# Global attention: turning the maxima ahead of the values, and another place for the empty unit of the bank ring

## The chip, the cores and the metric
The kernel runs on one core of one Trainium2 chip. The metric is the device time of one execution in microseconds, the median of several runs.

## The reference
`x` is layer-normalised to `xn`. The result is `x`, plus a causal attention on `xn` (4 batches, 1024 positions, 16 heads of 16), plus two layers of local attention with gated MLPs on `xn`. The change lies in the causal attention alone:

```python
qkv = jnp.einsum('bte,fe->btf', query, in_proj_weight).reshape(b, t, 3, H, D)
...
q = q / math.sqrt(D)
scores = jnp.einsum('bhqd,bhkd->bhqk', q, k)
...
scores = jnp.where(causal[None, None], scores, jnp.float32(-jnp.inf))
attn = jax.nn.softmax(scores, axis=-1)
out = jnp.einsum('bhqk,bhkd->bhqd', attn, v)
```

## The kernel before
The 64 units of batch and head are worked in 32 pairs. Scores are computed twice: a first pass (`scores`, into `ps_s`, four banks) from which DVE takes the row maxima, and a second, transposed pass (`scores_t`, into `ps_t`, three banks) with the maxima folded in as extra rows, from which ACT takes the exponentials; `weighted` then multiplies these by the values. Each pass has nine tiles a pair (`TILES2`), so a step of PE goes in ninths: the second pass of this pair, the first pass two pairs ahead, and the values two tiles behind (`LAG = 2`). In between, the maxima of the next pair and the outputs of the pair before are turned by PE, through a bank of `ps_t`, and copied out by ACT. The three banks of `ps_t` are a ring: `units` numbers the 21 places of a pair, a place takes the bank of its number modulo 3, and `free_banks` waits for whoever had that bank last. ACT's order is fixed: the exponentials of a tile, and after the second, third and fifth tiles the copy of the sums, of the maxima and of the turned outputs.

Of the kernel before, what the change touches and what calls it, by code (L numbers as in the profile page):

```python
# [459 lines left out]
def number(i, j):  # L460

    return RING * i + j


def units(kind, n=0):


    shift = 0 if n < 3 else 2 if n < 5 else 3
    return {"tile": (2 * n + shift, 2 * n + 1 + shift), "maxima": (6,), "output": (12,)}[kind]


# [4 lines left out]
def bank_of(kind, n=0, h=0):  # L476

    return units(kind, n)[h] % 3


def taken_last(u, kind, n):


    def exists(u2, kind2):
        return u2 >= 0 and not (kind2 == "output" and u2 == 0) and not (kind2 == "maxima" and u2 == TWOS - 1) \
            or u2 == -1 and kind2 == "maxima"

    mine, found = units(kind, n), []
    for back in (0, -1):
        for kind2, n2 in ENTRIES:  # L490
            for h2, unit in enumerate(units(kind2, n2)):
                at = unit + PER_PAIR * back
                if exists(u + back, kind2) and at < mine[0] and any(m % 3 == unit % 3 for m in mine):
                    found.append((at, back, kind2, n2, h2))
    return max(found)[1:] if found else None
# [25 lines left out]
def attend(nc, ctx, tensor, psum, sem, w_qkv, w_o, w_raw, weights_in, q_parts, k_parts, neg_max, attn_out,  # L521
# [42 lines left out]
    def is_last(i, j, n=1):  # L564
        return isinstance(i, int) and number(i, j) >= TWOS - n

    def is_start(i, j, n=1):
        return isinstance(i, int) and number(i, j) < n

    def shifted(i, j, n):  # L570
        return i + (j + n) // RING, (j + n) % RING

    def score_bank(j, k, h):
        return 2 * ((TILES2 * j + k) % 2) + h
# [4 lines left out]
    with nc.Block() as block:  # L579
# [108 lines left out]
        def _(pe):  # L688
            def scores(i, j, k):


                count = TILES2 * number(i, j) + k
                if not isinstance(count, int) or count >= 2:
                    pe.wait_ge(bank_used, 2 * (count - 1))
                for (t, _), k0, n, at in FIRST_PASS[k]:
                    for h in range(2):
                        r = slice(64 * h, 64 * h + ROWS)
                        mm = pe.matmul(ps_s[:, score_bank(j, k, h), at:at + n], qs[j][r, t * P:(t + 1) * P], ks[j][r, k0:k0 + n],  # L698
                                       start=True, stop=True)
                mm.then_inc(s_made, 1)  # L700

            def free_banks(i, j, kind, n=0):


                taken = taken_last(number(i, j) if isinstance(i, int) else number(1, j), kind, n)
                if taken is None:
                    return
                back, kind2, n2, h2 = taken
                u = number(i, j) + back
                if kind2 == "tile":  # L710
                    pe.wait_ge(p_ready, 2 * (TILES2 * u + n2) + h2 + 1)
                elif kind2 == "maxima":
                    pe.wait_ge(max_hi, u + 2)
                else:
                    pe.wait_ge(turned_kept, u)

            def turn_maxima(i, j):
                pe.wait_ge(max_ready, number(i, j) + 1)
                pe.transpose(ps_t[0:2 * KT, bank_of("maxima"), 0:P], minus_max[j % 2][:].rearrange("p h t -> p (h t)"),
                             ident[:]).then_inc(max_turned, 1)  # L720

            def turn_output(i, j):

                pe.wait_ge(sums_ready, number(i, j) + 1)
                for c in range(CT):
                    mm = pe.transpose(ps_t[:, bank_of("output"), c * P:(c + 1) * P], sums[j % 2][:, c * P:(c + 1) * P], ident[:])
                mm.then_inc(out_turned, 1)

            def scores_t(i, j, n):

                free_banks(i, j, "tile", n)
                if n == 0:
                    pe.wait_ge(max_loaded[j], 32 * (i + 1))
                for (kt, _), lo, cols, at in SECOND_PASS[n]:
                    for h in range(2):
                        r = slice(64 * h, 64 * h + ROWS + 2)
                        mm = pe.matmul(ps_t[:, bank_of("tile", n, h), at:at + cols], ks[j][r, kt * P:(kt + 1) * P], qs[j][r, lo:lo + cols],  # L737
                                       start=True, stop=True)
                mm.then_inc(st_made, 1)

            def weighted(i, j, n):

                u = number(i, j)
                if n == 0:
                    pe.wait_ge(v_ready, u + 1)
                    if not is_zero(u):
                        pe.wait_ge(sums_ready, u)
                if n in MASKED:
                    pe.wait_ge(masked, len(MASKED) * u + MASKED.index(n) + 1)
                else:  # L750
                    pe.wait_ge(p_ready, 2 * (TILES2 * u + n + 1))
                for (kt, a), lo, cols, at in SECOND_PASS[n]:
                    for c in range(2):
                        tiles, place = columns_of(kt, a, c)
                        if not tiles:
                            continue
                        first, step_ = at + tiles[0] * P - lo, (tiles[-1] - tiles[0]) * P
                        for h in range(2):
                            g = 2 * c + h
                            held = buffer_of(j, n)[:, h, first:first + step_ + P]  # L760
                            if step_ > P:
                                held = held.rearrange("p (t n) -> p t n", n=P)[:, ::step_ // P, :]
                            mm = pe.matmul(ps_o[g * VW:(g + 1) * VW, place * P:(place + len(tiles)) * P], vs[j][:, h, kt, :],  # L763
                                           held, start=(kt, a) == (0, 0), stop=(kt, a) == ((7, 1), (5, 1))[c])
                mm.then_inc(pv_done, 1)

            def step(i, j):
                if not is_last(i, j, 2):
                    ia, ja = shifted(i, j, 2)
                    pe.wait_ge(loaded[ja], LOADS * (ia + 1))  # L770
                for n in range(TILES2):
                    scores_t(i, j, n)
                    if not is_last(i, j, 2):
                        scores(*shifted(i, j, 2), n)
                    if n >= LAG:
                        weighted(i, j, n - LAG)
                    elif not is_start(i, j):
                        weighted(*shifted(i, j, -1), TILES2 + n - LAG)
                    if n == 2 and not is_last(i, j):
                        free_banks(i, j, "maxima")  # L780
                        turn_maxima(*shifted(i, j, 1))
                    if n == 4 and not is_start(i, j):
                        free_banks(i, j, "output")
                        turn_output(*shifted(i, j, -1))
# [7 lines left out]
            for j in range(RING):  # L792
                step(0, j)
            with pe.Fori(1, TURNS - 1) as i:
                for j in range(RING):
                    step(i, j)
            for j in range(RING):
                step(TURNS - 1, j)
# [1092 lines left out]
```

## Time and profile before

| what | us |
|---|---|
| median of 3 runs | 2037.48 |
| lowest and highest run | 2035.44, 2062.41 |
| the profiled execution's own time | 2043.62 |
| its span in the profile | 2041.8 |
| PE busy (share of the span) | 1811.8 (89%) |
| DVE busy | 1486.3 (73%) |
| ACT busy | 1183.5 (58%) |
| POOL busy | 856.2 (42%) |
| PE transposed scores (L737), idle before | 17.3 |
| PE values (L763), idle before | 6.1 |
| PE first scores (L698), idle before | 20.0 |

PE is TensorE, DVE is VectorE, ACT is ScalarE, POOL is GpSimd. Shares are averages over stages with different limits; the attention's PE work begins at about 140 us and ends at about 607 us. Idle time counts where the engine is the one that the stage waits for.

### The profile page before, as it was taken

How to read it: one execution, taken by the hardware profiler on the slowest of the kernel's cores; microseconds unless marked ns; L12 is line 12 of the kernel's file. 1: busy time of each engine (PE TensorE's matmuls, PEld its weight loads, DVE VectorE, ACT ScalarE, POOL GpSimd, SP SyncE). 2: the span in 40 equal slices, each digit the busy share in tenths (PEclk: the TensorE clock that was granted, in tenths of full speed). 3: DMA queues.
4: the chain of work that ended last, by engine and by line, in shares of the span. 5: the costliest groups of instructions: out<-in, count | busy, mean ns of one | idle time of the engine just before them, and what ended most of it. 6: DMA issues, size and time to landing. Idle time of an engine off the chain costs nothing.

```text
span 2041.8 us, 42242 instructions
## 1 busy us (share of the span) xinstructions
PE 1811.8 (89%) x14144; PEld 1366.7 (67%) x14144; DVE 1486.3 (73%) x4478; ACT 1183.5 (58%) x2748; POOL 856.2 (42%) x863
## 2 busy tenths in 40 slices
PE   6659999999985999999996999789999999869998
PEld 5544444444434777777774888667777777668888
DVE  5447999999926888888885555378888888656554
ACT  3215888888863776776673333357767766723332
POOL 1001333333323555555552444255555555335454
PEclk9875999999967999999998999989999999989999
DMA  5742223333203101100102221121001101033330
GB/s 164 237 177 74 62 62 70 75 75 74 60 28 93 32 25 32 32 30 27 33 22 98 62 63 52 34 65 32 27 30 32 30 26 30 19 96 93 103 94 31
DMA packets 120925, 127.82 MB, mean 63 GB/s; under 512 B 13588, under 2 KB 104488, under 8 KB 120632
## 3 DMA queue, kind: packets, MB, share of 16 engines
q1 hardware_dynamic: 120760, 125.72, 21.0%
q8 instruction: 91, 1.49, 0.3%
q14 instruction: 74, 0.61, 0.1%
HBM read 83.12 MB, written 42.49 MB: 62 GB/s over the span
## 4 chain that ended last, share of the span: by engine, by line
PE 36%; DVE 26%; issue 4%; ACT 2%; DMA 1%; POOL 1%; DVEq 0%; SPq 0%; ACTq 0%; POOLq 0%
DVE plain L1670 9%; PE l_ps_k L403 8%; PE l_ps_s L1420 6%; PE l_ps_o L1332 6%; DVE plain L1680 5%; PE l_ps_s L1309 3%; PE l_ps_o L403 3%; PE l_ps_s L1290 3%; PE l_ps_h L403 3%; DVE plain L1734 2%; DVE plain L1657 2%; DVE rounded L1686 2%; DVE plain L1653 2%; PE l_ps_q L403 2%; DVE plain L1676 1%
## 5 line engine op out<-in xcount | busy, mean ns | idle before, releaser
L813 ACT ACTIVATE prob<-ps_t 128x512 f32<-128x512 f32 x576 | 313.2, 598 | 81.7 <-PE ps_t L737 77.8
L1502 ACT ACTIVATE plain<-plain 128x256 f32<-128x256 f32 x512 | 254.7, 499 | 76.0 <-DVE plain L1670 75.9
L1091 POOL TENSOR_TENSOR plain<-plain 128x512 f32<-128x512 f32 x128 | 131.0, 1044 | 299.4 <-DVE plain L1680 298.8
L403 PE MATMUL l_ps_k<-wqkv_s,rounded 128*128 128x512 f32 x768 | 219.9, 423 | 34.7 <-DVE plain L1657 23.6
L874 DVE CUSTOM_DVE_ANT_0 ps_s<-ps_s,causal 128x512 f32<-128x512 f32 (+3 forms) x512 | 235.1, 521 | 13.9 <-PE ps_s L698 7.1
L595 POOL TENSOR_SCALAR_AFFINE_SELECT prob<-prob 128x256 f32<-128x256 f32 x256 | 99.8, 408 | 310.4 <-ACT prob L813 310.2
L1083 POOL TENSOR_TENSOR plain<-plain 128x512 f32<-128x512 f32 x128 | 160.2, 1272 | 144.7 <-PE l_ps_s L1290 94.0
L763 PE MATMUL ps_o<-prob,vs 128*32 128x256 f32 (+1 forms) x2816 | 197.0, 371 | 6.1 <-ACT sums L820 4.9
L403 PEld LDWEIGHTS l_ps_k<-wqkv_s,rounded 128*128 128x128 f32 x768 | 139.2, 195 | 94.2 <-DVE plain L1657 37.9
L1085 POOL TENSOR_TENSOR plain<-plain,l_minus_half 128x16 f32<-128x16 f32 x64 | 186.4, 2913 | 0.2
L880 DVE TENSOR_REDUCE minus_far<-ps_s 128x1 f32<-128x512 f32 x256 | 164.5, 685 | 28.7 <-PE ps_s L698 25.8
L1320 PE MATMUL l_ps_s<-ident,plain 128*128 128x128 f32 x1024 | 152.8, 281 | 18.8 <-DVE plain L1680 9.1
L737 PE MATMUL ps_t<-qs,ks 50*128 50x512 f32 (+3 forms) x768 | 152.8, 436 | 17.3 <-ACT max_parts L829 16.9
L1680 DVE TENSOR_SCALAR plain<-plain 128x256 f32<-128x256 f32 x512 | 159.8, 354 | 9.1
L1320 PEld LDWEIGHTS l_ps_s<-ident,plain 128*128 128x128 f32 x1024 | 113.6, 141 | 59.8 <-DVE plain L1680 51.5
L698 PE MATMUL ps_s<-ks,qs 48*128 48x512 f32 (+3 forms) x768 | 133.8, 387 | 20.0 <-PEq L159 10.4
L1670 DVE CUSTOM_DVE_ANT_0 plain<-l_ps_s,mask_odd 128x256 f32<-128x256 f32 x256 | 95.4, 420 | 71.7 <-PE l_ps_s L1309 71.7
L1420 PE MATMUL l_ps_s<-w_s,rounded 128*128 128x256 f32 x1088 | 142.9, 286 | 5.2 <-POOL rounded L1111 5.2
L737 PEld LDWEIGHTS ps_t<-qs,ks 50*128 50x128 f32 x768 | 68.4, 195 | 117.4 <-ACT prob L813 88.1
L1420 PEld LDWEIGHTS l_ps_s<-w_s,rounded 128*128 128x128 f32 x1088 | 134.3, 190 | 9.6 <-POOL rounded L1111 7.0
L1512 ACT ACTIVATE plain<-l_ps_s 128x512 f32<-128x512 f32 x256 | 138.3, 593 | 3.7 <-PE l_ps_s L1320 3.4
L1670 DVE CUSTOM_DVE_ANT_0 plain<-l_ps_s,mask_even 128x256 f32<-128x256 f32 x256 | 95.3, 420 | 58.0 <-PE l_ps_s L1309 57.9
(145 smaller groups left out, 3792.0 us busy)
## 6 DMA issues: line engine op xcount, KB each, us to landing
q_parts<-shared SPq DMA_DIRECT2D x32, 256.0 KB
k_parts<-shared SPq DMA_DIRECT2D x32, 256.0 KB
qs<-q_parts SPq DMA_DIRECT2D x64, 128.0 KB, 2.8
ks<-k_parts SPq DMA_DIRECT2D x64, 128.0 KB, 2.9
plain<-layer_in SPq DMA_DIRECT2D x128, 64.0 KB, 1.9
plain<-layer_in SPq DMA_DIRECT2D x64, 128.0 KB, 2.1
layer_mid<-plain SPq DMA_DIRECT2D x64, 128.0 KB, 1.7
plain<-layer_mid SPq DMA_DIRECT2D x32, 256.0 KB, 5.1
```

What stands on the lines that cost most here:

```text
L403: mm = pe.matmul(out, stationary(a, f), moving(b, f), start=n == 0, stop=n == len(steps) - 1)
L737: mm = pe.matmul(ps_t[:, bank_of("tile", n, h), at:at + cols], ks[j][r, kt * P:(kt + 1) * P], qs[j][r, lo:lo + cols], start=True, stop=True)
L763: mm = pe.matmul(ps_o[g * VW:(g + 1) * VW, place * P:(place + len(tiles)) * P], vs[j][:, h, kt, :], held, start=(kt, a) == (0, 0), stop=(k ...
L813: act.activation(buffer_of(j, n)[:, h], ps_t[:, bank_of("tile", n, h)], ACT.Exp).then_inc(p_ready, 1)
L874: ins = dve.tensor_tensor_reduce(made, made, causal[:, CHUNK - n:CHUNK], -1.0, -NEG, ALU.add, ALU.min, minus_max[half][:, h, t:t + 1])
L880: dve.tensor_reduce(minus_far[half][:, h, t - CT:t - CT + 1], ps_s[:, banks[h], :], AX.X, ALU.max, negate=True).then_inc(bank_used, 1)
L1085: pool.tensor_tensor(rnorm, norm2, minus_half[:], ALU.pow).then_inc(r_ready, 1)
L1320: mm = pe.transpose(turned_bank(p)[:, (2 * h2 + s) * P:(2 * h2 + s + 1) * P], prob[p][:, h2, s * P:(s + 1) * P], ident[:])
L1420: mm = pe.matmul(where, hid[:, a, f, rows], w2_s[:, b, f, :], start=f == 0 and n == 0 and not final, stop=f == FT and n == 1)
L1502: ins = act.activation(prob[p][:, h2, :], prob[p][:, h2, :], ACT.Exp, bias=minus_max[:, h:h + 1], scale=-1.0, accum_out=row_sum[:, h:h + 1])
L1670: ins = dve.tensor_tensor_reduce(prob[p][:, h2, :], score_half(p, h2), mask, -1.0, -NEG, ALU.add, ALU.min, minus_max[:, h:h + 1])
L1680: ins = dve.tensor_scalar(prob[p][:, h2, :], prob[p][:, h2, :], row_inv[:, h:h + 1], None, ALU.mult)
```

## The change
In the third ninth of PE's step the maxima are turned ahead of `weighted` instead of behind it. In the ring of banks the unit left empty moves from place 7 (right behind the maxima, place 6) to place 11 (right ahead of the turned outputs, place 12). So the fourth tile takes places 7 and 8 (banks 1 and 2, before: 8 and 9, banks 2 and 0), and the fifth places 9 and 10 (banks 0 and 1, before: 10 and 11, banks 1 and 2). By `taken_last` the waits of `free_banks` become these: the fourth tile waits for the second exponential of the third tile (before: for ACT's copy of the maxima); the turned outputs wait for the first exponential of the fifth tile (before: the second of the fourth). All others stay. ACT, DVE, POOL and SP keep their orders.

```diff
@@ def units(kind, n=0):
-    shift = 0 if n < 3 else 2 if n < 5 else 3
+    shift = 0 if n < 3 else 1 if n < 5 else 3
     return {"tile": (2 * n + shift, 2 * n + 1 + shift), "maxima": (6,), "output": (12,)}[kind]
@@ PE, def step(i, j):
                     scores_t(i, j, n)
                     if not is_last(i, j, 2):
                         scores(*shifted(i, j, 2), n)
+                    if n == 2 and not is_last(i, j):
+                        free_banks(i, j, "maxima")
+                        turn_maxima(*shifted(i, j, 1))
                     if n >= LAG:
                         weighted(i, j, n - LAG)
                     elif not is_start(i, j):
                         weighted(*shifted(i, j, -1), TILES2 + n - LAG)
-                    if n == 2 and not is_last(i, j):
-                        free_banks(i, j, "maxima")
-                        turn_maxima(*shifted(i, j, 1))
                     if n == 4 and not is_start(i, j):
                         free_banks(i, j, "output")
                         turn_output(*shifted(i, j, -1))
```

## Rows read from the trace of the kernel before

**Rows 1.** Busy time by engine, 300 to 450 us; then granted clock, DMA share, GB/s.

```profile
core 0: us, PE busy (x) PEld busy (x) DVE busy (x) ACT busy (x) POOL busy (x), PEclk, DMA share, GB/s
300.00:450.00 150.00, 140.91 (x1601) 71.29 (x1599) 142.88 (x476) 125.10 (x250) 49.94 (x124) 1.00 0.29 70
```

**Rows 2.** Waits, 150 to 600 us: waiter, awaited: total us, times, longest us.

```profile
PE ps_t L737 <- ACT max_parts L829: 16.9, 31, 0.6
...
DVE minus_far L880 <- PE ps_s L698: 13.2, 27, 1.8
...
PE ps_o L763 <- ACT sums L820: 4.9, 18, 0.3
```

**Rows 3.** Timeline of one pair: start us, length us, engine, line, operation.

```profile
347.77 1.10 ACT L813 ACTIVATE prob<-ps_t 128x512 f32<-128x512 f32 x2
...
348.71 0.28 PE L719 MATMUL ps_t<-ident,minus_max 128*16 128x128 f32 x1
...
349.50 0.50 PE L737 MATMUL ps_t<-qs,ks 50*128 50x512 f32 x2 [0.51 <-ACT max_parts L829]
...
361.96 0.28 PE L719 MATMUL ps_t<-ident,minus_max 128*16 128x128 f32 x1
```

## The prediction
> In the global attention stage one pair of heads follows another every 13.25 us, from one turn of the maxima to the next [rows 3]. In the stretch from 300 to 450 us PE is busy 94% and DVE 95%, at the full granted clock, while ACT has 17% of room [rows 1]. So PE's order sets the pace, with DVE close behind: 142.88/150 of 13.25 us is 12.62 us of DVE work per pair.
>
> Before the change PE idles twice around the maxima. The fourth tile of transposed scores takes the bank that the maxima have just left, so it waits for ACT to copy them: 16.9 us over 31 pairs, 0.54 us each. The first values of a pair wait for ACT's sums: 4.9 us in 18 pairs [rows 2]. After the change the turn of the maxima (0.28 us) falls into that second gap, and the fourth tile waits only for the third tile's exponentials. These run 347.77 to 348.87 us in the pair shown, so the tile could start near 348.98 instead of 349.50 [rows 3], an estimate of 0.52 us per pair, 16 us over 31. DVE can't follow all of it: it waits for PE only 13.2 us in 27 times [rows 2], and about 0.3 us of that per steady pair is room; beyond it PE will wait for a free score bank. I take 0.35 us for 31 pairs, 11 us, since pairs at half clock keep the full gain.
>
> Strongest way to the other side: the turned outputs now wait for the first exponential of the fifth tile instead of the last of the fourth. If that exposed one exponential, half of 1.10 us [rows 3], in each pair, 17 us would be lost against 11 gained, and the time would be near 2044 us.
>
> I predict 2026.5 us, in a range of 2016 to 2038 us; chances 0.02 for faster by over 2%, 0.96 for within 2%, 0.02 for slower by over 2%.

## The result, and the profile after

The changed kernel took 2017.51 us (median of 6 runs, 2009.78 to 2019.20), the kernel before, run beside it, 2041.11 us (6 runs, 2030.94 to 2062.41). The ratio is 0.9899, 95% interval 0.9863 to 0.9936: 1.0% faster. Executions more than 1.5% above the fastest of their kernel are left out of all ratios, fits and means below; only some of the kernel before were.

| what | before | after |
|---|---|---|
| span in the profile, us | 2041.8 | 2015.7 |
| PE busy, us | 1811.8 | 1796.6 |
| DVE busy, us | 1486.3 | 1481.0 |
| first PE instruction behind the attention (L1267), at us | 628.3 | 600.8 |
| from there to the end of the span, us | 1413.5 | 1414.9 |

So the attention is 27.5 us shorter, 1.4 us of that goes again behind it, and the two spans differ by 26.1 us.

The row of after that answers to [rows 1], busy time by engine from 300 to 450 us, in the same columns:

```profile
300.00:450.00 150.00, 147.21 (x1662) 74.05 (x1658) 146.66 (x497) 128.41 (x261) 52.17 (x129) 1.00 0.32 73
```

PE goes from 140.91 to 147.21 us busy, DVE from 142.88 to 146.66, at the same full clock: the same work stands closer together.

The waits of after from 150 to 600 us, the lines that answer to [rows 2]:

```profile
PEld ps_t L726 <- ACT prob L813: 6.4, 25, 0.4
...
DVE minus_far L880 <- PE ps_s L698: 5.0, 7, 1.2
PE ps_t L737 <- ACT prob L813: 4.3, 25, 0.3
```

Two rows of before are gone from this view: PE's wait for the copy of the maxima (16.9 us) and its wait for the sums (4.9 us). In their place is a short wait of the fourth tile for the third tile's exponentials, 4.3 us in 25 times. DVE's wait for PE before the reductions (L880) fell from 13.2 to 5.0 us; the row of its other wait for PE, `DVE ps_s L874 <- PE ps_s L698`, has 7.1 us before and 5.7 after. PE's matmuls of the turned outputs (L726) show no wait for an exponential; only their weight loads do (6.4 us in 25 times), and these did so before the change too (5.9 us in 25 times).

The timeline of one pair after, the lines that answer to [rows 3]:

```profile
350.98 0.60 ACT L820 ACTIVATE sums<-ps_o 128x512 f32<-128x512 f32 x1
...
351.46 1.10 ACT L813 ACTIVATE prob<-ps_t 128x512 f32<-128x512 f32 x2
...
351.50 0.28 PE L719 MATMUL ps_t<-ident,minus_max 128*16 128x128 f32 x1
...
351.82 0.64 PE L763 MATMUL ps_o<-prob,vs 128*32 128x256 f32 x8
...
352.57 0.25 ACT L829 ACTIVATE max_parts<-ps_t 16x128 fp32r<-16x128 f32 x1
...
352.61 0.50 PE L737 MATMUL ps_t<-qs,ks 50*128 50x512 f32 x2 [0.15 <-ACT prob L813]
...
364.19 0.28 PE L719 MATMUL ps_t<-ident,minus_max 128*16 128x128 f32 x1
```

The turn of the maxima now runs while ACT copies the sums, the values follow without an idle, and the fourth tile starts at 352.61 us, while the copy of the maxima (352.57 to 352.82) still runs. From the third tile's exponentials to the fourth tile's matmuls it is 352.61 - 351.46 = 1.15 us, before 349.50 - 347.77 = 1.73 us: 0.58 us less.

A steady measure of a pair is taken from two turns of the maxima that lie 16 pairs apart, in the part at full clock. In before:

```profile
295.55 0.28 PE L719 MATMUL ps_t<-ident,minus_max 128*16 128x128 f32 x1
...
508.12 0.28 PE L719 MATMUL ps_t<-ident,minus_max 128*16 128x128 f32 x1
```

and in after:

```profile
287.80 0.28 PE L719 MATMUL ps_t<-ident,minus_max 128*16 128x128 f32 x1
...
491.67 0.28 PE L719 MATMUL ps_t<-ident,minus_max 128*16 128x128 f32 x1
```

That is 212.57 / 16 = 13.286 us per pair before and 203.87 / 16 = 12.742 us after, 0.544 us less, or 16.9 us over 31 pairs. The two spans differ by 26.1 us, so some 9 us are something else. The largest piece of it is seen at the end of the attention, in the columns of [rows 1]. Before:

```profile
577.00:604.00 27.00, 26.90 (x194) 11.39 (x194) 0.51 (x2) 17.32 (x32) 5.72 (x14) 0.50 0.04 12
```

and after:

```profile
554.00:578.00 24.00, 19.76 (x229) 8.51 (x227) 0.51 (x2) 19.79 (x40) 7.40 (x18) 1.00 0.04 14
```

In the traced execution of before the granted clock fell to 0.50 (1.2 GHz) at 577 us, for the last two pairs; in the 20 us ahead of that PE was busy 18.16 us. In the one of after it stayed at 1.00 (2.4 GHz). From the last turn of the maxima to the last turn of the outputs it took 606.03 - 574.95 = 31.1 us before and 578.56 - 554.3 = 24.3 us after, 6.8 us less. A smaller piece is a dip in before between 536 and 540 us (granted clock 0.57 there), in a pair that took 14.50 us.

### The profile page after: what moved, and what is told of

The parts are those of the page before. It is cut to its first block, busy times and chain, and to the rows that moved or that the text cites. A ratio compares the mean times of both kernels' runs of the same rounds, so it can differ in the third digit from the quotient of the medians.

```text
span 2015.7 us, 42248 instructions
## 1 busy us (share of the span) xinstructions
PE 1796.6 (89%) x14144; PEld 1358.8 (67%) x14144; DVE 1481.0 (73%) x4478; ACT 1178.1 (58%) x2748; POOL 855.2 (42%) x863
## 4 chain that ended last, share of the span: by engine, by line
PE 36%; DVE 26%; issue 5%; ACT 2%; DMA 1%; POOL 1%; DVEq 0%; SPq 0%; ACTq 0%; POOLq 0%
DVE plain L1670 9%; PE l_ps_k L403 8%; PE l_ps_s L1420 6%; PE l_ps_o L1332 6%; DVE plain L1680 5%; PE l_ps_s L1309 4%; PE l_ps_o L403 3%; PE l_ps_h L403 3%; PE l_ps_s L1290 3%; DVE plain L1734 2%; DVE plain L1657 2%; DVE rounded L1686 2%; DVE plain L1653 2%; PE l_ps_q L403 1%; DVE plain L1676 1%
## 5 line engine op out<-in xcount | busy, mean ns | idle before, releaser
L874 DVE CUSTOM_DVE_ANT_0 ps_s<-ps_s,causal 128x512 f32<-128x512 f32 (+3 forms) x512 | 235.1, 522 | 8.8 <-PE ps_s L698 5.7
L763 PE MATMUL ps_o<-prob,vs 128*32 128x256 f32 (+1 forms) x2816 | 189.5, 359 | 2.8 <-issue 1.0
L880 DVE TENSOR_REDUCE minus_far<-ps_s 128x1 f32<-128x512 f32 x256 | 162.0, 685 | 20.3 <-PE ps_s L698 17.2
L737 PE MATMUL ps_t<-qs,ks 50*128 50x512 f32 (+3 forms) x768 | 148.1, 423 | 5.7 <-ACT prob L813 4.3
L698 PE MATMUL ps_s<-ks,qs 48*128 48x512 f32 (+3 forms) x768 | 134.0, 388 | 19.6 <-PEq L159 9.9
```

The lines of the kernel that those rows point to most:

```text
L874: ins = dve.tensor_tensor_reduce(made, made, causal[:, CHUNK - n:CHUNK], -1.0, -NEG, ALU.add, ALU.min, minus_max[half][:, h, t:t + 1])
L880: dve.tensor_reduce(minus_far[half][:, h, t - CT:t - CT + 1], ps_s[:, banks[h], :], AX.X, ALU.max, negate=True).then_inc(bank_used, 1)
```

## The experiments

Theory: the gain is PE's wait for ACT's copy of the maxima, which goes because the fourth tile no longer takes the bank of the maxima. First rival: the gain is the earlier turn, which fills PE's gap behind the sums. Second rival: a part of the gain is the granted clock. Behind them stands the prediction's own step, that DVE can't follow a faster PE.

### The ring alone (ring_only)

```diff
-    shift = 0 if n < 3 else 2 if n < 5 else 3
+    shift = 0 if n < 3 else 1 if n < 5 else 3
```

The maxima stay behind the values.

> Only the empty unit of the ring moves; the maxima are still turned behind the values. Theory (the gain is PE's wait for ACT's copy of the maxima, which goes when the fourth tile's banks are those of the third tile): the fourth tile can start when the turn of the maxima has ended, 348.71 + 0.28 us instead of 349.50 in the pair of the trace before, 0.5 us per pair, so 15 to 17 us faster than before and within about 3 us of the full change. Rival (the gain is the earlier turn of the maxima, which fills PE's gap behind ACT's sums): little is gained here, 0 to 5 us.

Measured: 2019.30 us (before beside it 2043.48), ratio 0.9896, interval 0.9820 to 0.9972. The steady pair took (508.42 - 304.55) / 16 = 12.742 us. One pair in its timeline:

```profile
354.96 0.64 PE L763 MATMUL ps_o<-prob,vs 128*32 128x256 f32 x8 [0.27 <-ACT sums L820]
...
355.53 0.28 PE L719 MATMUL ps_t<-ident,minus_max 128*16 128x128 f32 x1
...
355.75 0.50 PE L737 MATMUL ps_t<-qs,ks 50*128 50x512 f32 x2
```

The fourth tile follows the turn without any wait. The gap behind the sums (0.27 us) is still there, and the pair is as short as in the full change. The theory's 0.5 us per pair is what came; the rival's 0 to 5 us in all is out. At half clock the gain is as large. The second trace of the kernel before (told below) and this one have pairs in a row at 0.50, first before, then the ring alone:

```profile
188.10 0.38 PE L719 MATMUL ps_t<-ident,minus_max 128*16 128x128 f32 x1
...
253.54 0.38 PE L719 MATMUL ps_t<-ident,minus_max 128*16 128x128 f32 x1
```

```profile
183.42 0.38 PE L719 MATMUL ps_t<-ident,minus_max 128*16 128x128 f32 x1
...
225.87 0.38 PE L719 MATMUL ps_t<-ident,minus_max 128*16 128x128 f32 x1
```

That is 65.44 / 3 = 21.81 us and 42.45 / 2 = 21.23 us per pair, 0.59 us less.

### The order alone (order_only)

```diff
+                    if n == 2 and not is_last(i, j):
+                        free_banks(i, j, "maxima")
+                        turn_maxima(*shifted(i, j, 1))
                     if n >= LAG:
                         weighted(i, j, n - LAG)
                     elif not is_start(i, j):
                         weighted(*shifted(i, j, -1), TILES2 + n - LAG)
-                    if n == 2 and not is_last(i, j):
-                        free_banks(i, j, "maxima")
-                        turn_maxima(*shifted(i, j, 1))
```

The ring stays as before.

> Only the turn of the maxima moves ahead of the values; the empty unit stays behind the maxima, so the fourth tile still takes the bank of the maxima and waits for ACT's copy. Theory (bank wait): ACT copies right behind the third tile's exponentials instead of 0.15 us later, so 0.1 to 0.2 us per pair, 3 to 6 us faster than before. Rival (earlier turn fills the gap of 0.28 us): at least 0.28 us in each pair, 9 us or more, and most of the 20 us.

Measured: 2021.92 us, ratio 0.9914, interval 0.9879 to 0.9950; the steady pair took (501.67 - 295.04) / 16 = 12.914 us, 0.372 us less than before. One pair:

```profile
346.69 0.28 PE L719 MATMUL ps_t<-ident,minus_max 128*16 128x128 f32 x1
...
347.04 0.64 PE L763 MATMUL ps_o<-prob,vs 128*32 128x256 f32 x8
...
347.78 0.25 ACT L829 ACTIVATE max_parts<-ps_t 16x128 fp32r<-16x128 f32 x1
...
348.08 0.50 PE L737 MATMUL ps_t<-qs,ks 50*128 50x512 f32 x2 [0.40 <-ACT max_parts L829]
```

The gap of 0.28 us is filled, and the wait for the copy falls from 0.51 to 0.40 us: 0.39 us together, and 0.37 us are measured. My expectation had counted only the second of these, 0.1 to 0.2 us, and missed. The rival was right about this half on its own. But the parts don't add: 0.372 and 0.544 us alone would make 0.916, and both together give 0.544. Once the ring is moved, turning earlier brings nothing more to the steady pair.

### Before and after once more (before_again, after_again)

Unchanged kernels, for a second trace of each.

> The kernel before once more, for a second trace. If the half granted clock over the last two pairs (577 to 604 us, which cost about 7 us of the difference between the two traces) belongs to the kernel before, it is seen here again; if it comes and goes by itself, it need not be. The ratio to before is 1 in either case, and the 31 pairs from the first turn of the maxima to the last take 425 us again.

Measured: 2041.28 us, ratio 0.9989, interval 0.9947 to 1.0031. Its steady pair took (549.70 - 337.07) / 16 = 13.289 us, as in the first trace. The 31 pairs didn't take 425 us again but 450.9, since in this trace the clock rose only at about 260 us (195 in the first). Nor did the low clock at the end come back in the same place: the last two pairs ran at 1.00 until about 614 us and at 0.50 only from there, and from the last turn of the maxima to the last turn of the outputs it took 629.07 - 601.84 = 27.2 us, not 31.1. So how much of the end runs at half clock changes between executions of one kernel.

> The changed kernel once more, for a second trace and a second ratio. By the theory the 31 pairs from the first turn of the maxima to the last take 406 us again, 19 to 20 us less than before, and the ratio is near 0.990. If the rival holds (a part of the gain is the granted clock at the end of the attention), traces of the same kernel differ by about 7 us there.

Measured: 2014.03 us, ratio 0.9876, interval 0.9803 to 0.9949; the steady pair (492.30 - 288.44) / 16 = 12.741 us, and the 31 pairs 554.9 - 148.1 = 406.8 us, within a microsecond of the forecast. In the second trace, too, the clock stayed at 1.00 to the end of the attention.

### The ring alone once more (ring_again)

The edit of the ring alone again, with more executions.

> The empty unit of the ring moved alone, once more, for the granted clock. In the executions so far every kernel that turns the maxima behind the values (before, and this one) had a mean granted clock from 0.934 to 0.960, and every kernel that turns them ahead one from 0.951 to 0.961. If the place of the turn sets this, the clocks of this kernel spread down to 0.945 or less again, in a third or more of its executions, and its times spread over 20 us. If it is chance between chips and hours, they stay above 0.950 like those of the full change. In either case the steady pairs take 12.75 us.

Measured: 2018.29 us (before beside it 2045.35), ratio 0.9866, interval 0.9834 to 0.9899; the steady pair (521.66 - 317.78) / 16 = 12.742 us again. Its mean clocks were 0.949 to 0.959, one of six below 0.950: neither the spread down to 0.945 that was expected if the place of the turn sets the clock, nor all above 0.950. What sets it was not found here.

What the clock is worth can be taken out. Over 68 executions for which a clock is listed I fitted time against the execution's mean granted clock, with one slope and one level per kernel. (The profiled execution of before, 2043.62 us at 0.946, is not among them; with it the slope is 16.5 and no level moves by over 0.1 us.) The slope is 16.6 us less per 0.01 of clock (standard error 0.6), and the times scatter by 1.8 us around the lines:

| kernel | executions | mean clock | mean time, us | time at clock 0.954, us | steady pair, us |
|---|---|---|---|---|---|
| before | 34 | 0.9501 | 2040.0 | 2033.5 | 13.29 |
| order alone | 10 | 0.9543 | 2022.0 | 2022.5 | 12.91 |
| ring alone | 10 | 0.9523 | 2019.0 | 2016.2 | 12.74 |
| full change | 10 | 0.9550 | 2014.9 | 2016.5 | 12.74 |
| full change, more DVE work | 4 | 0.9550 | 2021.5 | 2023.1 | 12.91 |

At one clock the full change saves 17.0 us, the ring alone 17.3, the order alone 11.0. By the steady pairs it should be 31 x 0.544 = 16.9 and 31 x 0.372 = 11.5 us. The two measures were taken independently, and they agree within a microsecond.

### More work for DVE (dve_load)

```diff
+    spare = [tensor(ctx, f"spare{n}", [P, P]) for n in range(2)]
...
                     if k == 6 and not is_start(i, j):
                         invert_sums(*shifted(i, j, -1))
+                    if k == 6 and not is_last(i, j, 2):
+                        for n in range(2):
+                            dve.tensor_copy(spare[n][:], ident[:])
```

Put into the full change; the copies are never read.

> The full change, and DVE also copies a 128x128 tile twice in each of 30 pairs behind the inverted sums, about 0.4 us more DVE work per pair (an estimate). This tests the step of the prediction by which DVE can't follow a faster PE. DVE is busy 97.8% of the full change's steady pairs of 12.7 us, which leaves 0.28 us. If what is left is room, 0.1 to 0.2 us per pair show in the steady pairs and 3 to 6 us in the time; if DVE already sets the pace, the whole 0.4 us show, 12 us in the time; if its busy time counts gaps that can be filled, the pairs stay at 12.7 us and nothing is lost.

Measured: 2018.95 us, ratio to before 0.9899, interval 0.9853 to 0.9945 on four executions; at one clock 6.6 us slower than the full change (2023.1 against 2016.5, standard errors 0.9 and 0.6). The steady pair took (487.92 - 281.37) / 16 = 12.909 us, 0.167 us more. DVE's timeline in the full change and in this kernel, in that order, tells what the copies really take:

```profile
308.20 0.25 DVE L892 RECIPROCAL rsum<-turned 128x16 f32<-128x16 f32 x1
308.37 0.28 DVE L874 CUSTOM_DVE_ANT_0 ps_s<-ps_s,causal 128x128 f32<-128x128 f32 x1
```

```profile
301.87 0.25 DVE L893 RECIPROCAL rsum<-turned 128x16 f32<-128x16 f32 x1
302.04 0.29 DVE L903 COPY spare<-ident 128x128 f32<-128x128 f32 x2
302.25 0.29 DVE L875 CUSTOM_DVE_ANT_0 ps_s<-ps_s,causal 128x128 f32<-128x128 f32 x1
```

From the start of the copies to the start of the next instruction it is 0.21 us, half of my 0.4. So of 0.21 us of added DVE work 0.17 come out in the pair: in the full change DVE has at most some 0.04 us of room left. The 0.28 us per pair that it stands idle there is no room, or nothing would have come out. The weight loads of the first scores (PEld), 290 to 490 us, first in the full change, then here, show PE being held up by it:

```profile
PEld ps_s L698 <- DVE minus_far L880: 1.9, 4, 0.5
...
PEld ps_s L698 <- DVE minus_max L874: 0.6, 4, 0.2
```

```profile
PEld ps_s L699 <- DVE minus_max L875: 4.2, 18, 0.2
...
PEld ps_s L699 <- DVE minus_far L881: 1.8, 4, 0.5
```

It is also the likely reason why the ring alone and the full change end at the same 12.742 us: PE's own waits differ in them, DVE's work doesn't (from 300 to 450 us it is busy 146.69 and 146.66 us). But no run added work to DVE with the ring moved alone, and there the wait that went, 0.51 us, is by itself nearly the whole 0.544; so for the ring alone this stays an inference.

## Why the prediction was right, and where it was too small

The main cause of the measured outcome: the fourth tile of transposed scores no longer takes the bank that the maxima have just left, so PE doesn't wait for ACT's copy of them (16.9 us over 31 pairs before, no such wait after). With the empty unit of the ring moved alone a steady pair took 12.742 us instead of 13.286, and with times compared at the same mean granted clock the kernel was 17.3 us faster; the full change has the same pair and 17.0 us.

- The wait for the copy goes: right. The prediction put the start of the fourth tile 0.52 us earlier; in the pair read after the change it is 0.58 us earlier measured from the third tile's exponentials, and the average pair is 0.544 us shorter. That pairs at half clock keep the full gain was right too: 21.81 us per pair before and 21.23 with the ring moved alone.
- The turn of the maxima fits into PE's gap behind the sums: right as a mechanism, and worth 0.28 us where the bank wait is kept (with the order moved alone the pair was 0.372 us shorter, the other 0.1 us being an earlier copy). In the full change it adds nothing: PE gets to the fourth tile sooner and waits 0.15 us there for the exponentials, and DVE has almost no room for more.
- "DVE can't follow all of it": this is the step that was mis-sized. I took about 0.3 us of room per pair from DVE's listed waits for PE and set the gain at 0.35 us. (It read only the larger row of them, 13.2 us in 27 times; a second had 7.1 us in 8.) DVE could follow by 0.54 us, and ended almost without room: with 0.21 us of DVE work added to the full change, 0.17 us came out in the pair. The step left a term out. DVE's idle before was (150 - 142.88) / 150 x 13.286 = 0.63 us per pair, and after it is 0.28: that is the 0.35 us that were forecast. The other 0.20 us are busy time: it shrank from 12.66 to 12.46 us per pair, as instructions that stand back to back overlap in the record, while the mean length of one stayed (a reduction 685 ns in both). In the pair read before, four reductions came in two bursts:

```profile
348.71 1.28 DVE L880 TENSOR_REDUCE minus_far<-ps_s 128x1 f32<-128x512 f32 x2
...
350.28 1.29 DVE L880 TENSOR_REDUCE minus_far<-ps_s 128x1 f32<-128x512 f32 x2 [0.29 <-PE ps_s L698]
```

  In the pair read after they come in one:

```profile
352.42 2.48 DVE L880 TENSOR_REDUCE minus_far<-ps_s 128x1 f32<-128x512 f32 x4
```

  That is 350.28 + 1.29 - 348.71 = 2.86 us against 2.48. The Trainium skill, page "Perfetto Trace Analysis", section "Identifying the Most-Contended Engine", calls occupancy a fair measure of how close Vector is to its limit. In this case it named the right second engine, but the busy time overstated what the work needs: 12.66 us in a pair before, 12.46 us for the same work after.
- The way to the other side, the turned outputs waiting for a first exponential of the fifth tile, 17 us if it were exposed in each pair: it cost nothing that can be seen. In the pair read, that exponential starts at 354.51 us and takes about 0.55, while PE is at the values until about 355.16, when the turn begins. PE shows no wait for it, and the weight loads of that turn wait for exponentials hardly longer than before (6.4 us in 25 times against 5.9 us in 25).
- The size. The forecast was 2026.5 us, 11 us less than 2037.48, and 2017.51 was measured, 9.0 us below it and only 1.5 us above the low end of the range given (2016 to 2038). At one clock the order and the bank brought 17 us, 6 more than forecast, all by the mis-sized step. The other 3 us are clock: by the fit of time against mean clock, 2037.48 lies 4.0 us above the level of before at a clock of 0.954 (2033.5), and 2017.51 lies 1.0 us above that of the change (2016.5). Over all executions used (34 of before, 10 of after) the means are 2040.0 and 2014.9 us, 25.1 us apart, of which 17.0 stand at one clock and 0.0049 x 1660 = 8.1 belong to a mean clock of 0.9550 instead of 0.9501. The prediction had no term for the clock, so that the number stayed in its range owes something to luck.
- What stays open: whether the change itself raises the clock. Of 40 repeated executions of before with a listed clock 22 had a mean clock below 0.950; of 34 of the changed kernels (either half, both, or both with more DVE work) 3 had. With the ring moved alone, the turn still behind the values, it was 2 of 10; with the turn ahead 1 of 24, and among these none of the 10 that kept most of PE's wait for the copy. So neither the shorter wait nor the place of the turn can be ruled out, and no run here isolates a cause.

## What to carry to other kernels

In a ring of few banks, look at who had the bank last that the next tile takes. Here a small product (16x128) sat in the ring between two large tiles, and its copy, queued behind two exponentials on ACT, held up PE in each round; one empty place on the right side of it was worth 0.54 us per pair, and the reordering that seemed to go with it was worth nothing on top (0.372 us per pair alone). The Trainium skill, page "Perfetto Trace Analysis", section "Matmuls" under "Optimizing Tensor Performance", says that independent groups should rotate through banks so that emptying one overlaps the next group; the runs agree, and add that the order of the ring's places decides whether it does.

Two gains on one engine don't add up when something else stands close behind: here 0.372 and 0.544 us alone made 0.544 together. And the room of the second engine is not its list of waits. With the order moved alone, the list for 290 to 490 us had no wait of DVE for PE, and yet the pair took 12.914 us, 0.17 more than DVE reached with the ring moved. Add a known piece of work to the engine and see how much comes out.

## What the runs showed of the hardware that was not expected

The granted clock stayed at half with PE recorded as busy throughout. In the trace of the ring alone, 164 to 228 us:

```profile
164.00:228.00 64.00, 64.00 (x431) 29.36 (x429) 40.04 (x127) 34.61 (x68) 13.36 (x33) 0.50 0.18 40
```

PE shows no idle in 64 us and is at 0.50 (1.2 GHz) all the time; the clock rose only between 228 and 232 us. In the full change it rose between 188 and 192 us, after the same kind of work, and in a second trace of the kernel before only at about 260 us. A steady pair costs 21.2 to 21.8 us at half clock and 12.7 to 13.3 at full, so where it rises moves the time by many microseconds. By the fit of time against mean clock (16.6 us per 0.01, scatter 1.8 us) most of the spread between executions of one kernel goes with the clock. The Trainium skill, page "TensorE: Matmul & The Clock Gate", part "The HAM clock gate", says that the default state is throttled and that activity releases the throttle. That PE stands at 0.50 while it is idle between the stages (608 to 620 us of before) agrees with it; that 64 us without a recorded idle of PE didn't release it does not, nor does the fall at 577 us of before, ahead of which PE was busy 18.16 of 20 us; here the measurement decides. No run here shows why.

DVE instructions overlap in the record when they stand back to back. Four reductions of 128x512 elements from PSUM, 0.685 us each on average, took 2.48 us in one burst and 1.28 or 1.29 us in twos. Two copies of 128x128 elements in SBUF, recorded at 0.213 us each (median), added 0.21 us together from their start to the start of the next instruction.
